# Perceiver layer on eight cores: batch 0's attention scores in fp32 from 64-row tiles, without its slots of bf16 parts

## The chip, the cores and the metric

One Trainium2 chip, eight cores, each working on four of the 32 batches with the same program and no exchange. The metric is the device time in microseconds of the slowest core; the profile is one execution, read on its slowest core (core 5).

## What is computed

```python
x   = x + xattn(layernorm(x), ctx)   # 64 queries, 1601 keys of ctx, 16 heads of 8
x   = x + attn(layernorm(x))         # self-attention over 64 tokens, LoRA on q and v
x   = x + ffn(layernorm(x))          # 8 experts (128 -> 512 -> 128), top 2, SiLU gate
# xattn: q = xq@Wq.T+bq; k = c@Wk.T+bk; v = c@Wv.T+bv; softmax(q k^T / sqrt(8)) v @ Wo.T
```

Everything is fp32 in the reference. x is (32, 64, 128), ctx (32, 1601, 128).

## The kernel before

A core has four batches `b`; heads come in eight pairs, a pair in one matmul's 128 query columns (2 heads x 64 queries), and pairs in two groups `g` of four. A unit is (b, g); there are eight, 0 to 7, in order.

In a unit, attention goes twice over the scores. S1 makes them with queries on the output rows, in chunks of about 400 keys (`CUTS`): 4 pairs x 4 chunks are 16 matmuls, each read by VectorE with one maximum (`chunk_max`). `split_max` forms the negated row maxima, splits them into three bf16 parts, and `max_to_rows` turns these into a row in PSUM, which ScalarE copies (`rows`) into rows 96 to 98 of `Qst`. S2 makes the scores again, keys on the output rows, 13 tiles `m` of 128 keys, maxima already subtracted through those three rows; ScalarE takes the exponential into `P` (`exp`), and `av` multiplies by V in four tiles of 32 columns. Row sums come from columns of ones in V.

For S2 (and S1 of batches 1 to 3) scores are bf16 matmuls of 96 rows: six slots of 16 rows, in which high, middle and low bf16 parts of K and Q are paired (`K_PART`, `Q_PART`). K of a batch is one fp32 matmul a chunk (`k_chunk`), copied with its bias (`k_in`); then come the high part, the rest, the middle part and the low part (`k_high`, `k_rest`, `k_middle`, `k_low`; for batches 0 and 1 on ScalarE and POOL, for 2 and 3 on POOL and VectorE), and twelve DMAs a batch from SP move the parts into `Kst` (`k_slots`). `Kst` and `Kpart` have two buffers.

Batch 0's S1 is fp32 already, as it comes before slots exist: `K0` holds its K in 32-row blocks (a block is a pair of each group), and S1 is a 32-row tile of the array (`first_k_chunk`, `s1` with b == 0). Its S2 is from slots like all others. So in the front TensorE makes K of batch 0 twice (`K0` and slots), K of batch 1, S1 of unit 0 and eight of the sixteen S1 chunks of unit 1, and V of batch 0.

Within a unit the order on each engine is written out by tables, indexed by unit and tile: `S1_AT` (S1 of later units behind each S2 tile; `S1_AHEAD` says how many chunks of a unit come during the one before the last), `K_AT`, `KMID_AT`, `V_AT`, `AV_AT`, `M_AT` (maxima of the next unit), `L_AT` (products of self-attention's weights), `STAGE_AT` (stages of self-attention of batches 0 and 1). TensorE runs them in the order of `step`: S2, S1, K, V, AV, row of maxima. Dummy matmuls (`KEEP`) follow the first four S2 tiles. PSUM: banks 3 to 5 are S2's (`S2_BANKS` = 3), 6 AV's, 7 is shared (`psM`, used in the order of `uses`), 0 to 2 (in front also 6 and 7) S1's.

After unit 7 come self-attention of batches 2 and 3 and the experts.

Of the kernel before, what the change touches and what calls it, by code (L numbers as in the profile page):

```python
# [15 lines left out]
ALU = mybir.AluOpType  # L16
# [5 lines left out]
B = B_ALL // CORES  # L22
# [26 lines left out]
S1_AT = [[0, 4, 0, 4, 0, 0, 0, 0, 0, 0, 0, 0, 0],  # L49
# [7 lines left out]

S1_AHEAD = {1: 8, 2: 0, 3: 5, 4: 5, 5: 11, 6: 8, 7: 10}
M_AT = [10, 10, 10, 9, 5, 9, 7]
K_AT = {(0, 1): 0, (0, 4): 1, (0, 6): 2, (0, 9): 3}  # L60
KMID_AT = {(0, 6): 0, (0, 12): 1, (1, 1): 2, (1, 4): 3}

K_AT_FIRST = {(0, 7): 0, (0, 8): 1, (0, 9): 2, (0, 11): 3}
KMID_AT_FIRST = {(0, 11): 0, (1, 0): 1, (1, 2): 2, (1, 8): 3}
KEEP = {0: 5, 1: 5, 2: 5, 3: 5}
KEEP_LAST = 24
K1_MID_AT = {1: 0, 3: 1, 6: 2, 8: 3}
V_AT = [{0: 0, 2: 1, 6: 2, 9: 3}, {2: 0, 4: 1, 6: 2, 7: 3}, {0: 0, 3: 1, 5: 2, 7: 3}, {}]
# [11 lines left out]
AV_AT = {5: range(0, 4), 9: range(4, 9), MT + 1: range(9, MT)}  # L80
READ_OUT_AT = 3
# [15 lines left out]
N_FILLS = 6  # L97
# [11 lines left out]
STAGE_AT = {'turn': 8, 'q': 10, 'k': 11, 'v': 14, 's0': 17, 's1': 19, 'w0': 27, 'w1': 30, 'values': 31, 'project': 34}  # L109
# [18 lines left out]
FIRST = [("ident", 128), ("WqT0", 128), ("WkT0", 128), ("bq0", 1), ("bk0", 1), ("block_heads", 2 * GROUPS)]  # L128
# [11 lines left out]
def column(pack, name):  # L140
# [10 lines left out]
    "cross": (128, width(CROSS)),  # L151
# [57 lines left out]

def uses():  # L210
# [23 lines left out]
IN_FRONT = [("k0", 0, 0), ("k0", 0, 1), ("k", 0, 0), ("k", 0, 1), ("k0", 0, 2), ("k", 0, 2), ("k0", 0, 3), ("k", 0, 3)]  # L234
IN_FRONT += [("k", 1, c) for c in range(NCUT)] + [("v", 0, 0), ("m", 0, 0)] + [("v", 0, c) for c in range(1, NV)]
# [9 lines left out]
def perceiver(nc, t, out):  # L245
# [41 lines left out]
    with ctx:  # L287
# [111 lines left out]
        def k_bank(b, c):  # L399
            return psM if b >= 2 else ps[:, front_bank("k", b, c), :]  # L400
# [4 lines left out]
        def rest_of(b, c):  # L405
            return (Krest if b else Krest0)[:, c, 0:CUTS[c][1]]
# [6 lines left out]
        base_in = sem("base_in")  # L413
        cross_in = sem("cross_in")
# [114 lines left out]
        def _(sp):  # L529
# [65 lines left out]
            sp.wait_ge(qst_done, GROUPS * B)  # L595
# [9 lines left out]
        def _(pool):  # L605
# [19 lines left out]
            def k_high(b, c):  # L625
# [58 lines left out]

            for b in range(B):
                for c in range(NCUT):
                    if b + 2 < B:
                        k_high(b + 2, c)
                    if c == HC - 1 and b:
                        divide(b - 1, 1)  # L690
                    if b + 2 < B:
                        k_low(b + 2, c)
                if b == B // TILES:
                    inverse_deviations(pool, 1)
# [1035 lines left out]
```

## Time and profile before

| | us |
|---|---|
| median of 3 runs (203.96 to 205.75) | 204.62 |
| profiled execution | 204.58 |
| its span on core 5 (cores: 200.4 to 202.6) | 202.6 |
| TensorE busy (share of the span) | 189.6 (94%) |
| VectorE busy | 149.7 (74%) |
| ScalarE busy | 109.4 (54%) |
| POOL busy | 59.2 (29%) |

Busy time of TensorE is the union of modelled matmul spans, in which short idle times vanish; a stretch is better judged by the starts of its matmuls. A fp32 matmul leaves two records. The S2 matmuls start at 30.04 (unit 0), 46.15, 62.06, 77.78, 93.20, 104.87, 120.40 and 133.39 us (unit 7), the last at 141.6.

### The profile page before, as it was taken

How to read it: one execution, taken by the hardware profiler on the slowest of the kernel's cores; microseconds unless marked ns; L12 is line 12 of the kernel's file. 1: busy time of each engine (PE TensorE's matmuls, PEld its weight loads, DVE VectorE, ACT ScalarE, POOL GpSimd, SP SyncE). 2: the span in 40 equal slices, each digit the busy share in tenths (PEclk: the TensorE clock that was granted, in tenths of full speed). 3: DMA queues.
4: the chain of work that ended last, by engine and by line, in shares of the span. 5: the costliest groups of instructions: out<-in, count | busy, mean ns of one | idle time of the engine just before them, and what ended most of it. 6: DMA issues, size and time to landing. Idle time of an engine off the chain costs nothing.

```text
span 202.6 us, 5927 instructions; the slowest of 8 cores (200.4 to 202.6 us)
## 1 busy us (share of the span) xinstructions
PE 189.6 (94%) x2384; PEld 149.2 (74%) x2384; DVE 149.7 (74%) x383; ACT 109.4 (54%) x219; POOL 59.2 (29%) x94
## 2 busy tenths in 40 slices
PE   8799999779899999999999999999999999999994
PEld 8443566447565766876888777788898889899993
DVE  6847879403999799988988887837687585777563
ACT  2538857766546765677667658777412434222220
POOL 8845808476402254420013000130022040400000
PEclk9999999999999999999999999999999999999999
DMA  6832589969944989359892191000000000000000
GB/s 131 235 140 78 120 143 289 215 156 210 185 175 107 213 172 291 126 117 217 168 317 94 32 349 39 0 3 3 5 2 0 3 0 3 0 16 0 0 3 15
DMA packets 7057, 22.15 MB, mean 109 GB/s; under 512 B 1123, under 2 KB 2659, under 8 KB 6643
## 3 DMA queue, kind: packets, MB, share of 16 engines
q1 hardware_dynamic: 6886, 21.57, 41.4%
q8 instruction: 19, 0.31, 0.6%
q10 hardware_dynamic: 144, 0.20, 0.4%
q14 instruction: 8, 0.07, 0.2%
HBM read 11.32 MB, written 0.13 MB: 57 GB/s over the span
## 4 chain that ended last, share of the span: by engine, by line
PE 73%; DVE 16%; issue 4%; ACT 3%; POOL 2%; ACTq 0%; POOLq 0%; DVEq 0%
PE ps L842 11%; PE ps L1044 11%; PE ps L825 10%; PE ps L1057 6%; DVE mxc L1398 6%; PE ps L798 6%; PE ps L771 5%; PE ps L792 5%; PE ps L758 4%; PE ps L997 3%; PE ps L747 2%; PE ps L976 2%; PE ps L852 2%; DVE Kst L1323 1%; POOL P L681 1%
## 5 line engine op out<-in xcount | busy, mean ns | idle before, releaser
L1398 DVE TENSOR_REDUCE mxc<-ps 128x1 f32<-128x400 f32 (+2 forms) x128 | 65.1, 563 | 14.3 <-PE ps L798 10.0
L1172 ACT ACTIVATE P<-ps 128x512 f32<-128x512 f32 x104 | 58.1, 599 | 23.4 <-PE ps L825 23.2
L825 PE MATMUL ps<-Qst,Kst 99*128 99x128 bf16 x416 | 37.3, 220 | 0.5 <-ACT V L1163 0.5
L825 PEld LDWEIGHTS ps<-Qst,Kst 99*128 99x128 bf16 x416 | 27.3, 98 | 12.1 <-issue 6.5
L842 PE MATMUL ps<-P,V 128*32 128x128 f32 (+1 forms) x832 | 27.9, 275 | 0.6 <-issue 0.6
L798 PE MATMUL ps<-Kst,Qst 96*128 96x400 bf16 (+2 forms) x96 | 26.5, 334 | 1.6 <-DVE mxc L1398 1.0
L842 PEld LDWEIGHTS ps<-P,V 128*32 128x32 f32 (+1 forms) x832 | 21.2, 109 | 5.8 <-issue 2.9
L1286 ACT ACTIVATE sil<-ps 128x512 f32<-128x512 f32 x16 | 9.5, 596 | 25.2 <-PE ps L1044 25.1
L621 POOL TENSOR_TENSOR Kpart<-Krest,Kpart 128x400 bf16<-128x400 f32 (+2 forms) x12 | 11.2, 932 | 23.5 <-DVE Kpart L1384 16.2
L1057 PE MATMUL ps<-W2T_sb,hT 128*128 128x128 f32 x128 | 17.3, 279 | 0.3 <-DVE hT L1599 0.3
L1044 PE MATMUL ps<-xnT,W3T_sb 128*128 128x128 f32 x128 | 17.1, 277 | 0.0
L1044 PE MATMUL ps<-xnT,W1T_sb 128*128 128x128 f32 x128 | 17.1, 276 | 0.0
L1594 DVE SCALAR_TENSOR_TENSOR sil<-sil,ps 128x512 f32<-128x512 f32 x16 | 11.0, 685 | 7.9 <-ACT sil L1286 7.8
L645 POOL TENSOR_TENSOR On<-O,den 128x128 f32<-128x128 f32 x8 | 3.7, 456 | 44.4 <-DVE den L1423 44.3
L1057 PEld LDWEIGHTS ps<-W2T_sb,hT 128*128 128x128 f32 x128 | 15.6, 192 | 0.7 <-DVE hT L1599 0.5
L1044 PEld LDWEIGHTS ps<-xnT,W3T_sb 128*128 128x128 f32 x128 | 15.6, 192 | 0.2 <-issue 0.2
L1044 PEld LDWEIGHTS ps<-xnT,W1T_sb 128*128 128x128 f32 x128 | 15.6, 192 | 0.1
L798 PEld LDWEIGHTS ps<-Kst,Qst 96*128 96x128 bf16 x96 | 8.5, 97 | 5.6 <-DVE mxc L1398 4.1
L1163 ACT ACTIVATE V<-ps 128x512 f32<-128x512 f32 (+1 forms) x16 | 8.2, 516 | 7.7 <-PE ps L771 7.6
L1599 DVE SCALAR_TENSOR_TENSOR hT<-sil,ps 128x512 f32<-128x512 f32 x16 | 11.0, 687 | 1.4 <-DVE sil L1594 0.9
L771 PEld LDWEIGHTS ps<-cross_sb,ctxT_sb 128*128 128x128 f32 (+1 forms) x78 | 9.6, 187 | 2.2 <-ACT V L1163 0.8
L771 PE MATMUL ps<-cross_sb,ctxT_sb 128*128 128x128 f32 (+1 forms) x78 | 10.8, 279 | 0.2 <-ACT Krest L1141 0.2
(157 smaller groups left out, 271.1 us busy)
## 6 DMA issues: line engine op xcount, KB each, us to landing
Kst<-Kpart SPq DMA_DIRECT2D x48, 200.1 KB, 4.5
W3T_sb<-in_W3T SPq DMA_DIRECT2D x1, 2048.0 KB, 11.9
W1T_sb<-in_W1T SPq DMA_DIRECT2D x1, 2048.0 KB, 10.9
W2T_sb<-in_W2T SPq DMA_DIRECT2D x1, 2048.0 KB, 10.6
ctxT_sb<-in_ctxT SPq DMA_DIRECT2D x2, 800.5 KB, 8.3
W1T_sb<-in_ctxT SPq DMA_DIRECT2D x1, 800.5 KB, 8.0
self_sb<-in_self SPq DMA_DIRECT2D x1, 779.0 KB, 6.0
cross_sb<-in_cross SPq DMA_DIRECT2D x1, 448.0 KB, 10.6
```

Source lines behind the costliest of these rows:

```text
L621: nc.gpsimd.tensor_tensor(Kpart[:, b % 2, 2, at:at + w], rest_of(b, c), Kpart[:, b % 2, 1, at:at + w], ALU.subtract).then_inc(klo_done, 1)
L771: last = mm(v_bank(b, c)[0:w, 128 * (m - VT * c):128 * (m - VT * c) + 128], ctx_of[b][:, 128 * m:128 * m + w], of_cross("WvT"), start=True ...
L792: mm(to, Q0[block, g, :], K0[block, at:at + w], start=True, stop=True).then_inc(s1_done, 1)
L798: mm(to, Qst[0:ROWS, b, g, j, :], Kst[0:ROWS, b % 2, GP * g + j, at:at + w], start=True, stop=True).then_inc(s1_done, 1)
L825: last = mm(psS2[:, n % S2_BANKS, 128 * j:128 * j + 128], Kst[0:ROWS + 3, b % 2, GP * g + j, 128 * m:128 * m + 128], Qst[0:ROWS + 3, b, g, ...
L842: last = mm(psO[32 * j:32 * j + 32, 0:128], V[0:w, b % 2, m, GP * g + j, :], P[0:w, n % P_SLOTS, 128 * j:128 * j + 128], start=(m == 0), s ...
L1044: last = mm(ps[:, 1 + 2 * which + n % 2, w * i:w * i + w], W[:, e, 128 * m:128 * m + 128], xnT[:, tokens], start=True, stop=True)
L1057: last = mm(ps[:, 5 + j % 2, 128 * k:128 * k + 128], hT[:, j % 2, at:at + 128], W2T[:, e, m, :], start=(m == 0), stop=(m == HT - 1))
L1172: nc.scalar.activation(P[:, n % P_SLOTS, :], psS2[:, n % S2_BANKS, :], ACT.Exp).then_inc(exp_done, 1)
L1398: v.tensor_reduce(mxc[:, g, j, c:c + 1], ps[:, s1_bank(number), 0:CUTS[c][1]], AX.X, ALU.max)\
L1594: v.scalar_tensor_tensor(sil[:, n % 2, :], sil[:, n % 2, :], 1.0, ps[:, 1 + n % 2, :], ALU.add, ALU.mult)\
L1599: v.scalar_tensor_tensor(hT[:, j % 2, w * at:w * at + 512], sil[:, n % 2, :], 0.5, ps[:, 3 + n % 2, :], ALU.mult, ALU.mult).then_inc(h_don ...
```

## The change

Batch 0 no longer has slots. `K0` and `Q0` get a copy for each group, in which a 32-row block holds one pair: row 0 is one in K (from the bias) and the negated maximum in Q, rows 1 to 16 the pair's channels. Q has two "sides" (pair 0 or 1 of two neighbouring blocks), with the other pair's rows zero, so that a 64-row tile of the array (`first_s2`) makes one pair's scores, halves of the array making two pairs at once, into two banks. A pair of key tiles shares the two banks, and `first_exp` reads both, 256 columns of each tile at a time. The row of maxima is now two fp32 matmuls (`max_to_rows` with b == 0), and VectorE adds it to `Q0` (`first_rows`). S1 of batch 0 stays in 32-row tiles.

K of batch 1, made in front before, is made in unit 0 by the path of batches 2 and 3 (POOL high part and rest, VectorE middle, POOL low). POOL's work is placed by tables too. `KEEP` is gone. In front, S1 of unit 1 has four chunks, not eight. All tables are new. Core of the diff:

```diff
-S1_AT = [[0, 4, 0, 4, 0, 0, 0, 0, 0, 0, 0, 0, 0],
-         [0, 0, 3, 0, 3, 0, 6, 2, 3, 1, 0, 2, 1],
+S1_AT = [[2, 1, 0, 2, 3, 0, 0, 2, 0, 1, 1, 0, 0],
+         [0, 0, 3, 2, 2, 2, 1, 0, 3, 2, 2, 1, 1],
...
-S1_AHEAD = {1: 8, 2: 0, 3: 5, 4: 5, 5: 11, 6: 8, 7: 10}
-KEEP = {0: 5, 1: 5, 2: 5, 3: 5}
+S1_AHEAD = {1: 4, 2: 0, 3: 3, 4: 4, 5: 10, 6: 9, 7: 12}
+K_AT = {(0, 0, 1): (1, 0), (0, 0, 2): (1, 1), (0, 0, 4): (1, 2), (0, 0, 8): (1, 3), (0, 0, 12): (2, 0), (0, 1, 3): (2, 1), (0, 1, 7): (2, 2), (0, 1, 9): (2, 3), (1, 0, 0): (3, 0), (1, 0, 3): (3, 1), (1, 0, 4): (3, 2), (1, 1, 0): (3, 3)}
+KMID_AT = {(0, 0, 6): (1, 0), (0, 0, 7): (1, 1), (0, 0, 9): (1, 2), (0, 0, 11): (1, 3), (0, 1, 5): (2, 0), (0, 1, 8): (2, 1), (0, 1, 10): (2, 2), (0, 1, 12): (2, 3), (1, 0, 10): (3, 0), (1, 1, 1): (3, 1), (1, 1, 3): (3, 2), (1, 1, 6): (3, 3)}
-L_AT = {(1, 0, 0): 0, (1, 1, 12): 1, (2, 0, 3): 2, (2, 0, 7): 3}
+V_AT = [{0: 0, 1: 1, 6: 2, 10: 3}, {3: 0, 4: 1, 5: 2, 6: 3}, {1: 0, 3: 1, 5: 2, 6: 3}, {}]
+L_AT = {(0, 1, 12): 0, (1, 1, 12): 1, (2, 0, 3): 2, (2, 0, 10): 3}
-AV_AT = {5: range(0, 4), 9: range(4, 9), MT + 1: range(9, MT)}
+AV_AT = {6: range(0, 5), 10: range(5, 10), MT + 1: range(10, MT)}
...
+            def first_s2(g, tiles):
+                if tiles[0] == 0:
+                    pe.wait_ge(max_rows, g + 1)
+                    pe.wait_ge(k0_done, NCUT * (g + 1))
...
+                n = SCORE[0, g, tiles[0], 0]
+                wait(pe, exp_done, n + 2 - S2_BANKS)
+                for k, m in enumerate(tiles):
+                    for side in range(2):
+                        for half in range(2):
+                            rows = slice(64 * half, 64 * half + 64)
+                            at = 256 * k + 128 * side
+                            last = mm(psS2[:, (n + half) % S2_BANKS, at:at + 128], K0[rows, g, 128 * m:128 * m + 128],
+                                      Q0[rows, g, side, :], start=True, stop=True)
...
+            first_s1(0)
+            first_k_chunk(0, 2)
+            first_k_chunk(0, 3)
+            first_s1(1)
+            first_k_chunk(1, 0)
             v_chunk(0, 0)
+            first_s1(2)
+            first_k_chunk(1, 1)
+            v_chunk(0, 1)
+            first_s1(3)
+            first_k_chunk(1, 2)
+            v_chunk(0, 2)
+            first_k_chunk(1, 3)
+            v_chunk(0, 3)
             pe.wait_ge(made, 2)
             max_to_rows(0, 0)
...
+            def first_exp(g, tiles):
+                k = SCORE[0, g, tiles[0], 0]
+                act.wait_ge(s2_done, k + 2)
...
+                for half in range(2):
+                    nc.scalar.activation(P[:, at:at + count, 256 * half:256 * half + 256],
+                                         psS2[:, (k + half) % S2_BANKS, 0:256 * count]
+                                         .rearrange("p (t q) -> p t q", t=count), ACT.Exp).then_inc(exp_done, 1)
...
+            def first_rows(g):
+                dve.wait_ge(bank_full, USE["m", 0, g] + 1)
+                dve.wait_ge(q0_done, g + 1)
+                low = psM[:, 0:256].rearrange("p (s q) -> p s q", s=2)
+                v.tensor_tensor(Q0[:, g], Q0[:, g], low, ALU.add).then_inc(max_rows, 1)
...
+            sp.wait_ge(khi2_done, NCUT)
+            k_slots(1, 0, (0,))
+            sp.wait_ge(kmid2_done, NCUT)
+            k_slots(1, 0, (1,))
+            sp.wait_ge(klo_done, NCUT)
+            k_slots(1, 0, (2,))
+            k_slots(1, 1)
```

The first pack of weights grows from 390 to 520 columns (Wq and biases for both groups), `WkT01` is a DMA of its own, and SP issues cross ahead of ctx 1. Self-attention's projection moves from tile 34 to tile 35 of its own count, and the norm behind it from 35 to 36 and 38.

## Rows read from the trace of the kernel before

**Rows 1.** The page's first part: busy us of each engine, its share, its instructions.
```profile
PE 189.6 (94%) x2384; PEld 149.2 (74%) x2384; DVE 149.7 (74%) x383; ACT 109.4 (54%) x219; POOL 59.2 (29%) x94
```

**Rows 2.** Busy time by stretch, units 0 to 3; then clock, DMA share, GB/s.
```profile
30.04:46.15 16.11, 13.53 (x173) 8.79 (x173) 7.88 (x21) 11.83 (x25) 11.19 (x13) 1.00 0.87 221
46.15:62.06 15.91, 14.60 (x211) 10.78 (x208) 12.58 (x33) 9.61 (x20) 5.89 (x9) 1.00 0.72 169
62.06:77.78 15.72, 15.15 (x200) 10.04 (x200) 14.04 (x38) 10.38 (x20) 4.80 (x7) 1.00 0.83 191
77.78:93.20 15.42, 14.98 (x213) 11.12 (x211) 13.98 (x37) 10.38 (x20) 6.12 (x8) 1.00 0.61 168
```

**Rows 3.** Of these, VectorE's busy time in the maxima of S1 (L1398), units 2, 3.
```profile
62.06:77.78 15.72, 9.22 (x19) 1.00 0.83 191
77.78:93.20 15.42, 10.85 (x22) 1.00 0.61 168
```

**Rows 4.** TensorE's waits, 30.04 to 62.06 us: in total, times, longest.
```profile
PE ps L758 <- ACT Krest L1141: 1.4, 2, 0.9
PE ps L798 <- DVE mxc L1398: 0.7, 2, 0.5
PE ps L758 <- ACT Qst L1178: 0.7, 1, 0.7
```

**Rows 5.** Timeline of TensorE, front: start, duration, line, operands, records, idle before.
```profile
17.31 0.95 PE L792 MATMUL ps<-W3T_sb 32*128 32x400 f32 x8
18.20 0.94 PE L747 MATMUL ps<-ctxT_sb,first_sb 128*128 128x399 f32 x2
...
20.74 2.96 PE L758 MATMUL ps<-ctxT_sb,base_sb 128*128 128x402 f32 x8
23.54 1.05 PE L771 MATMUL ps<-cross_sb,ctxT_sb 128*128 128x128 f32 x8
24.92 0.38 PE L807 MATMUL ps<-identb,nmp 128*3 128x128 bf16 x4 [0.33 <-DVE nmp L1413]
...
28.10 1.12 PE L792 MATMUL ps<-W3T_sb 32*128 32x400 f32 x8
29.15 0.43 PE L771 MATMUL ps<-cross_sb,ctxT_sb 128*65 128x128 f32 x2
```

**Rows 6.** Timeline of TensorE in units 0 and 1.
```profile
30.04 0.38 PE L825 MATMUL ps<-Qst,Kst 99*128 99x128 bf16 x4 [0.45 <-ACT V L1163]
30.26 0.44 PE L921 MATMUL ps<-warm 128*128 128x128 bf16 x5
30.54 0.39 PE L825 MATMUL ps<-Qst,Kst 99*128 99x128 bf16 x4
...
42.22 1.30 PE L842 MATMUL ps<-P,V 128*32 128x128 f32 x40
43.45 0.40 PE L825 MATMUL ps<-Qst,Kst 99*128 99x128 bf16 x4
...
49.34 0.68 PE L798 MATMUL ps<-Kst,Qst 96*128 96x402 bf16 x3
```

**Rows 7.** The chain that ended last, a piece among the experts: start, us, what.
```profile
178.13 3.57 PE ps L1044 x32
```

**Rows 8.** Timelines of ScalarE, POOL and SP's queue; last, landing of the slots' DMAs.
```profile
38.59 0.59 ACT L1172 ACTIVATE P<-ps 128x512 f32<-128x512 f32 x1
...
19.07 0.95 POOL L621 TENSOR_TENSOR Kpart<-W3T_sb,Kpart 128x402 bf16<-128x402 f32 x1 [1.66 <-ACT Kpart L1154]
...
44.79 0.52 POOL L635 CAST Kpart<-Krest 128x400 bf16<-128x400 f32 x1
...
61.90 10.78 SPq L551 DMA_DIRECT2D Kst<-Kpart x12
...
DMA to landing us min/median/max: 2.7/4.5/8.4
```

More of the change, by code:

```diff
@@ L96 @@
 BLOCKS = 4
-N_FILLS = 6
+N_FILLS = 8
 WARM = 40
@@ L207, in s1_before, with scores_by @@
     return max((i + 1 for i in range(n) if s1_bank(i) == bank), default=0)
+SCORES = [(b, g, tiles[0], half) for b in range(B) for g in range(GROUPS) for tiles in tiles_of(b, g)
+          for half in range(1 if b else 2)]
+SCORE = {s: n for n, s in enumerate(SCORES)}
+def scores_by(b, g, m):
+    first = next(tiles[0] for tiles in tiles_of(b, g) if m in tiles)
+    return max(n for s, n in SCORE.items() if s[:3] == (b, g, first)) + 1
 def uses():
@@ L683, in weights, with step @@
                 pool.wait_ge(c_norm, n + 1)
-            for b in range(B):
[L686 to L694, printed above, removed]
-                if b == B - 1:
-                    for n in range(2):
-                        weights(n)
-                divide(b, 0)
+            def step(b, g):
+                prev = neighbour(b, g, -1)
+                for m in range(MT):
+                    tile = late(b, g, m)
+                    if tile == NORM_AT[1][0]:
+                        inverse_deviations(pool, 1)
+                    if m == DIVIDE_AT and there(*prev):
+                        divide(*prev)
+                    if (b, g, m) in K_AT:
+                        k_high(*K_AT[b, g, m])
+                    if (b, g, m) in KMID_AT:
+                        k_low(*KMID_AT[b, g, m])
+                    for n, at in enumerate(SUM_AT.values()):
+                        if at == tile:
+                            weights(n)
+            for b in range(B):
+                for g in range(GROUPS):
+                    step(b, g)
             divide(B - 1, 1)
@@ L931, in step @@
                 for m in range(MT):
-                    s2(b, g, m)
-                    if unit(b, g) == 0:
-                        keep_busy(KEEP.get(m, 0), psM)
+                    if b:
+                        s2(b, g, m)
+                    for tiles in tiles_of(b, g):
+                        if b == 0 and m == tiles[0]:
+                            first_s2(g, tiles)
                     for _ in range(s1_at(b, g)[m]):
                         s1(*todo.pop(0))
-                    if (c := k_at(b, g, m)) is not None:
-                        k_chunk(b + 2, c)
+                    if (b, g, m) in K_AT:
+                        k_chunk(*K_AT[b, g, m])
                     if g == 1 and m in V_AT[b]:
@@ L1404, in split_max @@
                 dve.wait_ge(max_done, S1_NUMBER[b, g, UC - 1] + 1)
+                if b == 0:
+                    dve.wait_ge(pads, 1)
+                    for side in range(2):
+                        last = v.tensor_reduce(nmx[:, side, 32 * side:32 * side + 65:64], mxc[:, g, side:GP:2, :], AX.X,
+                                               ALU.max, negate=True)
+                    last.then_inc(nm_chain, 5)
+                    return
                 v.tensor_reduce(nmf[:, g, :], mxc[:, g, :, :], AX.X, ALU.max, negate=True).then_inc(nm_chain, 1)
@@ L1713 @@
     same |= {
+        "WkT01": parts["WkT01"],
         "W1T": a[ff + "w1"].transpose(2, 0, 1), "W3T": a[ff + "w3"].transpose(2, 0, 1),
```

325 lines of the change are left out of this document (142 added, 183 removed), and 10 rows, old and new, of the table S1_AT.

## The prediction, made before the changed kernel had run

> **What bounds the kernel now.** I read the page's totals first [rows 1]: TensorE is busy 94% of the span, VectorE 74%. Its PE figure is modelled and a share is an average, so I cut the span at the first S2 matmul of each unit of attention (30.04, 46.15, 62.06, 77.78 us) and read busy times by stretch [rows 2]. The front takes 30.04 us; units 0 and 1 (batch 0, the part that is changed) take 16.11 and 15.91 us, and units 2 and 3 15.72 and 15.42. In unit 0 VectorE is busy only 7.88 us, so it bounds nothing there; in units 2 and 3 it is busy 14.04 and 13.98 us, of which 9.2 and 10.9 are the maxima of S1 [rows 3]. The reader is to see two regimes: batch 0 has room on every engine, while from unit 2 on VectorE has 1.7 and 1.4 us to spare.
>
> What stops TensorE between 30 and 62 us is small pieces: 1.4 us for ScalarE's copies of K, 0.7 for maxima, 0.7 for the row of maxima [rows 4]. Behind each of the first four S2 tiles come five dummy matmuls, 0.28 us a time (30.26 to 30.54) [rows 6]. So batch 0 is not bound by TensorE's work today. Added up by the prices below, that work is: 26 S2 tiles at 0.23 us (30.04 to 30.26 for one) 5.9, 20 dummies 1.1, S1 of unit 1 2.1, four K chunks 2.8, V 2.9, 22 AV tiles 4.9, 21 bf16 S1 3.6, changes of shape some 3; together about 26.3 of 32.0 us. Room for 5.7 us.
>
> **Unit prices.** A matmul of 128 fp32 columns takes 0.223 us (32 records, i.e. 16 matmuls, in 3.57 us) [rows 7]. An AV tile, four 32-column tiles side by side, takes the same: five in 1.23 us (42.22 to 43.45), so tiles of the array do run at once [rows 6]. Four 32-row S1 matmuls of 400 columns, 17.31 to 18.20, take 0.89 us together, where one K chunk of 128 rows takes 0.70 (four in 2.80, 20.74 to 23.54). The extra 0.2 us is what it costs to change the array's shape (128 rows, 32, 64, or 32 columns). A second reading: from 18.20 to 20.74 come two K chunks and one S1 group, 2.54 us where three at 0.70 are 2.10, so two changes cost 0.44 [rows 5]. The Trainium skill (TensorEngine Tiling (Array Packing), "Key Properties") says that changing the tiling mode drains the engine; the trace agrees that shape changes are not free. By that rule every 64-row group pays (the sum below), without it the sum would be some 6 us less, which is my faster rival.
>
> **The front: what is removed and added.** Gone: the four K chunks of batch 1 (2.80 us), one S1 group of unit 1 (28.10 to 29.15: 1.05), and the wait for the last V copy (0.45) [rows 5, 6]. K of batch 0 for the slots (four chunks) is replaced by K0 of group 1 (four chunks): nothing. Added: a second query projection, about 0.3. That gives 30.04 - 2.80 - 1.05 - 0.45 + 0.3 = 26.0; the maxima's row needs one VectorE operation and no split into three bf16 parts (today TensorE waits 0.33 us for that split). I take 25.7 us for the first S2, 4.3 earlier. Bounds: 25.0 if the whole chain hides, 26.5 if maxima come later, as K0, V and S1 now alternate.
>
> The slots' own work for batch 0 is dropped: ScalarE's high and middle parts, POOL's rests and low parts at 0.95 us each, twelve DMAs that take SP 0.9 us each (10.78 for twelve) [rows 8]. I price that at nothing more, since no TensorE wait of the front, save those counted, names it [rows 5]. The first pack is larger by a third and WkT01 is one DMA more, but cross moves ahead of ctx 1: nothing, up to 0.3.
>
> **Units 0 and 1: what is added.** One S2 tile becomes four 64-row matmuls, two halves of the array at once, in turn for two sides: 2 x 0.223 = 0.45 us for 0.23 today. No row shows 64-row tiles; the nearest are the 32-row ones, which run four at once. Bounds: 0.45 (halves side by side) and 0.89 (one after another); I take 0.45. Summed from the first S2 to unit 2:
> S2 26 x 0.446 = 11.6; a change of shape into each of 14 S2 groups, 14 x 0.2 = 2.8; S1 of unit 1, now 12 chunks in six groups (3, 2, 3, 2, 1, 1) between other shapes, 6 x 0.89 = 5.3, though a group is not full; K eight chunks (four of batch 1 moved in, four of batch 2) 8 x 0.70 = 5.6; V 13 x 0.223 = 2.9; AV 23 x 0.223 = 5.1; 19 bf16 S1 at 0.17 = 3.2; rows of maxima 0.8; the first weights product, moved from unit 2 to the end of unit 1, 1.0; some 12 other changes of shape, into K, V and AV, at 0.15 = 1.8. The sum is 40.1 us, dummies gone. TensorE is now the bound of batch 0: the two exponentials of a pair (0.6 us each [rows 8]) lie beside S1, K and AV, and with three banks the next pair starts once the first of them is done.
>
> **The moved stall.** K of batch 1 is now made in unit 0. Its last chunk comes on TensorE at tile 8: 25.7 plus five pairs of S2 5.5, four S1 groups 3.6, four K chunks 2.8, five AV tiles 1.1 and changes 0.8 is 39.5 us. It is copied (0.6), gets high part and rest on POOL (0.52 + 0.95), the middle on VectorE behind `first_rows(1)` (about 45) and the low part (0.95). SP then issues two slots of the middle and one of the low part (0.9 us each; the three of the high part went before), and they land 4.5 us after the issue [rows 8]: about 51 to 52 us. Queued behind that on TensorE: S1 of unit 2 at tile 2 of unit 1 (about 50.4: 6.3 us for the rest of unit 0 and 4.6 for the first three S2 tiles, two V chunks and three AV tiles) and, as the engine is in order, all of unit 1. I price the wait at 1.0 us, and 0.2 for the first S1 of unit 1, which waits for banks; bounds 0 and 3.5. Today S1 of unit 2 starts at 49.34 [rows 6].
>
> So unit 2 starts at 25.7 + 40.1 + 1.2 = 67.0 us, 4.9 later than 62.06. The weights product is then done (-1.0), but only three chunks of unit 3 are ahead instead of five (+0.5: VectorE's 0.49 each bounds it from above by 1.0). From there the 79 us to the end of attention and the experts hold the same operations in another order: 0. (Near the end of unit 7 the self-attention's projection moves one tile back, ahead of a stretch that dummies fill today: 0 to 0.5, I take 0.) Sum: +4.4 us. Its base is the profiled execution, 204.58 us (span 202.6 on its slowest core and 2.0 around it), and the median of the runs is 204.62: 209.0 us.
>
> **The rivals.**
> 1. *Changes of shape are hidden* (faster). The next group's weights may load while the last one streams. Against it: the 0.2 us of [rows 5] is there at each change. Without it, 14 S2 groups (2.8), six S1 groups (1.2) and the 12 others (1.8) lose 5.8 us; with the waits of 1.2 gone too, 7.0: 202.0. It decides where no more than 0.6 us of those 7.0 is left. Chance 0.14.
> 2. *Later units give it back* (same). Units 2 and 3 last 15.7 and 15.4 us with VectorE at 14.0 [rows 2]; tables laid anew may squeeze them to VectorE's own time: 1.7 + 1.4 = 3.1 us back, 205.9. Against it: VectorE's work there is as large as before, with two more maxima. Chance 0.21.
> 3. *Slots of batch 1 come later than I think*. A wait of 3.5 instead of 1.0 us at S1 of unit 2: 211.5; for it speak landings up to 8.4 us [rows 8]. It decides once the landing is past 53 us. Chance 0.12.
> 4. *The halves run one after another*: 26 x 0.446 = 11.6 us more, 220.6. Against it, the four 32-row tiles of [rows 5]. Chance 0.05.
> My forecast has the remaining 0.48, with its own range 207 to 211.
>
> **The numbers.** 1% is 2.0 us, about what can be told from no change. Faster than 202.6: rival 1 and a sliver of rival 2, 0.15. Between 202.6 and 206.6: most of rival 2 and the low edge of the forecast, 0.23. Slower: 0.62. The range, 204 to 213, leaves out rivals 1 and 4: 2 in 10.
>
> **What would show it.** Right: first S2 near 25.7, unit 1's near 45.5, unit 2's near 67; the four records of a 64-row group starting in twos, 0.11 us apart by pass; gaps of about 0.1 us ahead of and 0.1 in such a group; TensorE busy nearly throughout batch 0 with hardly a wait for ScalarE. Wrong: unit 2 before 64 us (work cheaper or hidden), or units 2 to 5 clearly under their 58.3 us of today, or S2 of a pair well over 1.1 us.

## The result, and the profile after

The changed kernel takes 216.64 us (median of four runs, 216.13 to 216.97) against 204.57 us for the kernel before beside it (203.96 to 205.75): a ratio of 1.059 (95% interval 1.056 to 1.063). The prediction was 209.0 us, range 204 to 213. The direction was right, the size was not: 12.1 us slower instead of 4.4, outside the range. Some executions of any kernel here run slower as a whole, with one die's cores at a lower clock; times and ratios leave them out.

The profiled run took 216.97 us, with a span of 215.2 us on its slowest core, core 6. The first part of its page, which answers to [rows 1]:

```profile
PE 199.3 (93%) x2470; PEld 155.7 (72%) x2470; DVE 150.3 (70%) x381; ACT 102.6 (48%) x203; POOL 54.6 (25%) x92
```

TensorE has 9.7 us more work by this count, ScalarE and POOL have less, VectorE the same. So the time is TensorE's. Where it went is read by stage. Between the profiled cores (core 5 before, core 6 after) the stages, cut at the first S2 of each unit, compare thus:

| stage | before, core 5 | after, core 6 | difference | predicted |
|---|---|---|---|---|
| front | 30.04 | 24.42 | -5.6 | -4.3 |
| unit 0 | 16.11 | 20.66 | +4.6 | +9.3 for both |
| unit 1 | 15.91 | 22.76 | +6.9 | |
| unit 2 | 15.72 | 14.62 | -1.1 | -0.5 |
| units 3 to 7 | 67.3 | 73.5 | +6.2 | 0 |
| experts to end | 57.4 | 59.2 | +1.8 | 0 |

The spans differ by 12.6 us (202.6 and 215.2), and the stages add up to that but for rounding. The table already shows the failure: at the first S2 of unit 2 the prediction was 0.8 us off (67.0 predicted, 67.84 measured), and 7.9 us came from where it had put nothing.

**Batch 0.** TensorE's timeline of the changed kernel, core 6, in batch 0 (columns as in [rows 5]):

```profile
24.42 1.16 PE L837 MATMUL ps<-W3T_sb 64*128 64x128 f32 x16
26.19 0.95 PE L782 MATMUL ps<-W3T_sb 32*128 32x400 f32 x6 [0.61 <-DVE mxc L1412]
27.07 0.94 PE L748 MATMUL ps<-ctxT_sb,base_sb 128*128 128x402 f32 x2
27.94 1.16 PE L837 MATMUL ps<-W3T_sb 64*128 64x128 f32 x16
29.03 0.94 PE L748 MATMUL ps<-ctxT_sb,base_sb 128*128 128x400 f32 x2
...
65.13 0.38 PE L803 MATMUL ps<-identb,nmp 128*3 128x128 bf16 x4 [1.14 <-DVE nmp L1434]
65.44 1.16 PE L837 MATMUL ps<-W3T_sb 64*128 64x128 f32 x16
```

A pair of S2 tiles takes 1.09 us from its start to that of the next group (27.94 to 29.03), its changes of shape in it: four times 0.223 is 0.89, and 0.2 is left, as predicted. The first pair, at 24.42, begins 1.3 us earlier than predicted. All waits of TensorE in batch 0, on core 5, whose clock stays at 1.00 throughout (first S2 at 22.7, unit 2 at 66.5):

```profile
PE ps L803 <- DVE nmp L1434: 1.1, 1, 1.1
PE ps L782 <- DVE mxc L1412: 0.6, 1, 0.6
PE ps L788 <- DVE mxc L1412: 0.4, 1, 0.4
PE ps L788 <- issue: 0.3, 1, 0.3
```

These are 2.4 us of 43.8. Not one is for ScalarE. The 0.3 us that the view can't give a releaser ("issue") stand before the first S1 that reads the slots of batch 1 and are taken as the wait for them. What stops TensorE longest is the row of maxima for unit 2, which waits for VectorE at the end of unit 1.

**Units 3 to 7.** Two cores at full clock make the fairest pair: core 0 before (units 3 to 7 from 75.6 to 143.0 us) and core 5 after (unit 2 from 66.5, units 3 to 7 from 81.1 to 153.0). Busy times by stretch, columns as in [rows 2], first core 0 before:

```profile
27.90:59.90 32.00, 28.11 (x379) 19.55 (x379) 20.43 (x54) 21.42 (x44) 17.06 (x21) 1.00 0.77 184
75.60:143.00 67.40, 66.27 (x1136) 52.75 (x1133) 53.70 (x149) 45.85 (x94) 12.18 (x23) 1.00 0.39 116
```

and core 5 after (batch 0, then unit 2, then units 3 to 7; the first two lines are units 0 and 1):

```profile
22.74:43.40 20.66, 20.05 (x226) 12.35 (x222) 11.21 (x27) 9.33 (x18) 9.34 (x12) 1.00 0.27 79
43.40:66.50 23.10, 21.32 (x271) 15.77 (x271) 13.54 (x31) 12.11 (x24) 9.48 (x13) 1.00 0.36 82
...
66.50:81.10 14.60, 13.83 (x193) 9.03 (x193) 13.53 (x38) 8.94 (x17) 6.65 (x9) 1.00 0.79 168
81.10:153.00 71.90, 68.45 (x1130) 52.56 (x1127) 54.94 (x150) 46.88 (x95) 10.83 (x21) 1.00 0.43 124
```

As many matmuls as before (1130 and 1136 records) take 4.5 us more: TensorE idles 3.4 us where it idled 1.1, and is counted busy 2.2 us more. They are not quite the same ones: one K chunk of batch 3 (0.67 us), made in unit 2 before, now lies at the start of unit 3 (`K_AT`), which is part of what unit 2 gave back. The waits of TensorE in units 3 to 7 on that core:

```profile
PE ps L803 <- DVE nmp L1434: 0.9, 1, 0.9
PE ps L705 <- DVE xn L1354: 0.5, 1, 0.5
PE ps L1011 <- ACT V L1233: 0.4, 1, 0.4
PE ps L864 <- ACT Qst L1192: 0.4, 1, 0.4
PE ps L1038 <- DVE O L1526: 0.3, 1, 0.3
```

Before, on core 0, this view has 0.8 us in all. The longest wait after lies in unit 5, where the row of maxima is now asked for at key tile 6 (`M_AT[5]`, 9 before). Unit 5 is also the unit that grew most, from 15.5 to 17.9 us; the others of the five changed by 1.0, 0.5, -0.3 and 0.9 us.

**The slowest core.** Core 6 takes 73.5 us for units 3 to 7, 1.6 us more than core 5. Busy times by stretch, core 6:

```profile
132.00:134.00 2.00, 1.53 (x36) 1.30 (x36) 1.83 (x9) 1.12 (x4) 0.00 (x0) 0.97 0.00 0
134.00:140.00 6.00, 5.93 (x107) 4.86 (x107) 2.69 (x7) 3.55 (x7) 0.00 (x0) 0.73 0.01 3
```

A mean granted clock of 0.73 over 6 us is 3.2 us at the lower level (1.2 GHz), which gives 1.6 us less work. TensorE had been busy three quarters of the 2 us before it. The stretch lies in unit 6, which on core 5 before (120.40 to 133.39 us) is all at 1.00. Cores 3 and 7 after have the same fall; cores 0, 1, 2, 4 and 5 run the same order without it, so the order makes it possible and doesn't settle it. The traces of all the kernels here bear that out: with the changed kernel's order of units 3 to 7, 10 of 48 cores have this fall in unit 6, and with the order of before (whole, or put back from unit 2 or 3 on) none of 56. Nor is the fall needed for the time: in the second of the four runs of the changed kernel (216.13 us) the slowest core ended at 214.3 us with a mean granted clock of 1.000.

Behind attention the last addition on VectorE ends at 211.45 us (211.10 + 0.35 in the chain that ended last) and the span at 215.2, 3.7 us later; before it was 200.57 and 202.6, 2.0 us. This isn't common to the cores after: core 5 has 2.0 us there too (208.42 and 210.4), and five of the eight take the 57.4 us of before from the experts to the end.

### The profile page after: what moved, and what is told of

Read it like the earlier page. It is cut to its first block, busy times and chain, and to the rows that moved or that the text cites. A ratio compares the mean times of both kernels' runs of the same rounds, so it can differ in the third digit from the quotient of the medians.

```text
span 215.2 us, 6051 instructions; the slowest of 8 cores (210.4 to 215.2 us)
## 1 busy us (share of the span) xinstructions
PE 199.3 (93%) x2470; PEld 155.7 (72%) x2470; DVE 150.3 (70%) x381; ACT 102.6 (48%) x203; POOL 54.6 (25%) x92
## 4 chain that ended last, share of the span: by engine, by line
PE 71%; DVE 16%; issue 4%; POOL 3%; DMA 2%; ACT 2%; ACTq 0%; POOLq 0%; DVEq 0%
PE ps L1058 10%; PE ps L854 10%; DVE mxc L1412 7%; PE ps L816 7%; PE ps L1071 6%; PE ps L837 6%; PE ps L788 5%; PE ps L782 5%; PE ps L748 4%; PE ps L761 4%; PE ps L740 3%; PE ps L1011 2%; DMA x_all<-in_x 2%; PE ps L990 2%; PE ps L864 2%
## 5 line engine op out<-in xcount | busy, mean ns | idle before, releaser
L1174 ACT ACTIVATE P<-ps 128x512 f32<-128x512 f32 x78 | 43.6, 599 | 21.4 <-PE ps L816 18.5
L854 PE MATMUL ps<-P,V 128*32 128x128 f32 (+1 forms) x832 | 28.7, 282 | 0.0
L816 PE MATMUL ps<-Qst,Kst 99*128 99x128 bf16 x312 | 28.1, 223 | 0.1
L788 PE MATMUL ps<-Kst,Qst 96*128 96x400 bf16 (+2 forms) x96 | 25.5, 334 | 1.5 <-DVE mxc L1412 0.7
L816 PEld LDWEIGHTS ps<-Qst,Kst 99*128 99x128 bf16 x312 | 20.8, 99 | 8.0 <-issue 3.6
L854 PEld LDWEIGHTS ps<-P,V 128*32 128x32 f32 (+1 forms) x832 | 22.0, 112 | 4.7 <-issue 2.7
L1184 ACT ACTIVATE P<-ps 128x512 f32<-128x512 f32 (+1 forms) x28 | 14.3, 564 | 16.9 <-PE ps L837 10.5
L837 PEld LDWEIGHTS ps<-W3T_sb 64*128 64x128 f32 x208 | 12.7, 187 | 5.6 <-ACT P L1184 3.1
L1071 PEld LDWEIGHTS ps<-W2T_sb,hT 128*128 128x128 f32 x128 | 15.5, 192 | 0.7 <-DVE hT L1623 0.5
L837 PE MATMUL ps<-W3T_sb 64*128 64x128 f32 x208 | 15.4, 286 | 0.0
L621 POOL TENSOR_TENSOR Kpart<-Krest,Kpart 128x400 bf16<-128x400 f32 (+2 forms) x12 | 11.2, 934 | 14.8 <-DVE Kpart L1396 14.6
L635 POOL CAST Kpart<-Krest 128x400 bf16<-128x400 f32 (+2 forms) x12 | 6.3, 529 | 31.8 <-ACT Krest L1155 31.7
## 6 DMA issues: line engine op xcount, KB each, us to landing
W1T_sb<-in_W1T SPq DMA_DIRECT2D x1, 2048.0 KB, 11.6
W1T_sb<-in_ctxT SPq DMA_DIRECT2D x1, 800.5 KB, 11.8
```

The source lines that it names most:

```text
L621: nc.gpsimd.tensor_tensor(Kpart[:, b % 2, 2, at:at + w], rest_of(b, c), Kpart[:, b % 2, 1, at:at + w], ALU.subtract).then_inc(klo_done, 1)
L788: mm(to, Qst[0:ROWS, b, g, j, :], Kst[0:ROWS, b % 2, GP * g + j, at:at + w], start=True, stop=True).then_inc(s1_done, 1)
L816: last = mm(psS2[:, n % S2_BANKS, 128 * j:128 * j + 128], Kst[0:ROWS + 3, b % 2, GP * g + j, 128 * m:128 * m + 128], Qst[0:ROWS + 3, b, g, ...
L837: last = mm(psS2[:, (n + half) % S2_BANKS, at:at + 128], K0[rows, g, 128 * m:128 * m + 128], Q0[rows, g, side, :], start=True, stop=True)
L854: last = mm(psO[32 * j:32 * j + 32, 0:128], V[0:w, b % 2, m, GP * g + j, :], P[0:w, n % P_SLOTS, 128 * j:128 * j + 128], start=(m == 0), s ...
L1071: last = mm(ps[:, 5 + j % 2, 128 * k:128 * k + 128], hT[:, j % 2, at:at + 128], W2T[:, e, m, :], start=(m == 0), stop=(m == HT - 1))
```

## The experiments

Four of the runs (the tables of before from unit 3 on, S1 in four groups, the later row of maxima, all mends together) are from another chip than the other seven. The kernel before took 203.1 to 206.1 us on it and 204.1 to 207.2 on the other, so differences of under 1 us between the two sets say nothing.

**One part alone: K of batch 1 into unit 0.** The kernel before with K of batch 1 made in unit 0, by the changed kernel's table; S2 of batch 0 stays in bf16 with its slots.

```diff
-K_AT_FIRST = {(0, 7): 0, (0, 8): 1, (0, 9): 2, (0, 11): 3}
-KEEP = {0: 5, 1: 5, 2: 5, 3: 5}
+K_AT = {(0, 0, 1): (1, 0), (0, 0, 2): (1, 1), (0, 0, 4): (1, 2), (0, 0, 8): (1, 3), (0, 0, 12): (2, 0),
+        (0, 1, 3): (2, 1), (0, 1, 7): (2, 2), (0, 1, 9): (2, 3), ...
+KEEP = {0: 5}
-IN_FRONT += [("k", 1, c) for c in range(NCUT)] + [("v", 0, 0), ("m", 0, 0)] + [("v", 0, c) for c in range(1, NV)]
+IN_FRONT += [("v", 0, 0), ("m", 0, 0)] + [("v", 0, c) for c in range(1, NV)]
```

> The kernel before with one part of the change: K of batch 1 is made in unit 0 (POOL high part and rest, VectorE middle), with the changed kernel's places for it, and dummies only behind the first S2 tile. Batch 0 keeps its slots, its bf16 S2 and eight S1 chunks of unit 1 in front. Theory A (the fp32 S2 of batch 0 is what costs, and the moved K fits in): the front shrinks by the four K chunks, 2.8 us; unit 0 had 5.7 us of room and takes them for 0 to 2.5, so 202 to 204.5 us. Rival B (the later K of batch 1 and its late slots cost): S1 of unit 2 waits for slots, units 0 and 1 grow by more than the 2.8, 206 us or more.

Measured: 219.29 us, ratio 1.068 (1.059 to 1.076), slower than the full change. TensorE's timeline, core 6, in the front and in unit 1:

```profile
22.77 0.59 PE L800 MATMUL ps<-identb,nmp 128*3 128x128 bf16 x4 [3.02 <-DVE nmp L1396]
...
46.81 0.40 PE L818 MATMUL ps<-Qst,Kst 99*128 99x128 bf16 x4
50.15 1.17 PE L791 MATMUL ps<-Kst,Qst 96*128 96x402 bf16 x3 [2.94 <-issue]
51.11 1.92 PE L764 MATMUL ps<-cross_sb,ctxT_sb 128*128 128x128 f32 x8
```

S1 of unit 2 waits 2.94 us for the slots of batch 1 (8.8 us on core 7, the slowest); the granted clock of core 6 is 0.83 on average from 50 to 60 us. The front did not get shorter: the first S2 starts at 29.2 to 30.6 us on seven cores and at 33.8 on one (27.9 to 30.0 before). In front, TensorE now waits 3.02 us for the row of maxima, where it waited 0.33 [rows 5]: the four K chunks of batch 1 (2.8 us) had filled the time in which VectorE makes that row. So rival 3 of the prediction is a real mechanism. That the slow fp32 unit 0 (20.7 us, 14.4 here) covers it in the changed kernel fits the two waits (0.3 and 2.9 us), though this kernel differs in its front too. The parts of the change can't be priced one by one.

**The order of later units.** The changed kernel with the tables of the kernel before, once from unit 2 on, once from unit 3 on. The edit of the second, cut to its main lines (the first also takes back unit 2's row of `S1_AT`, its AV, K of batch 3 and the places of two sums):

```diff
-         [3, 0, 3, 0, 3, 3, 2, 2, 2, 2, 1, 0, 1],
-         [1, 2, 2, 0, 1, 0, 0, 3, 0, 0, 2, 3, 1],
-         [3, 0, 1, 0, 1, 0, 3, 1, 2, 3, 1, 1, 3],
+         [4, 1, 3, 2, 1, 1, 1, 3, 0, 2, 3, 1, 1],
+         [1, 1, 1, 2, 1, 1, 1, 1, 0, 1, 1, 2, 0],
+         [2, 2, 1, 1, 1, 1, 1, 1, 2, 0, 2, 3, 1],
...
-M_AT = [10, 10, 10, 7, 7, 6, 10]
+M_AT = [10, 10, 10, 9, 5, 9, 7]
-STAGE_AT = {'turn': 8, 'q': 9, 'k': 10, 'v': 14, 's0': 16, 's1': 21, 'w0': 27, 'w1': 30, 'values': 34, 'project': 35}
+STAGE_AT = {'turn': 8, 'q': 10, 'k': 11, 'v': 14, 's0': 17, 's1': 19, 'w0': 27, 'w1': 30, 'values': 31, 'project': 34}
...
+AV_LATER = {5: range(0, 4), 9: range(4, 9), MT + 1: range(9, MT)}
```

From unit 2 on:

> The changed kernel with the tables of the kernel before for everything from unit 2 on (S1, maxima rows, K and middle parts of batch 3, V, AV, stages of self-attention, its norms and exponentials); two S1 chunks more in unit 2, as only three of unit 3 are ahead. Batch 0 is untouched. Between quiet cores of the two kernels (changed core 5, before core 0) units 3 to 7 are longer by 0.9, 0.6, 2.3, -0.3 and 1.0 us, 4.5 in all. Theory A (the new tables cause these): they go away, some 4 us less than the changed kernel: 212 to 213 us. Rival B (the state at the start of unit 2, with less done ahead, causes them): within 1 us of the changed kernel's 216.6.

Measured: 216.02 us, nearly as slow as the changed kernel. But units 3 to 7 are back at their times of before, 67.3 us on core 5, and it is unit 2 that takes 18.6 to 20.2 us instead of 14.6. Busy times of units 3 to 7, core 5:

```profile
86.40:153.72 67.32, 66.19 (x1135) 52.72 (x1132) 53.41 (x148) 45.85 (x94) 9.31 (x19) 1.00 0.38 111
```

TensorE's timeline in unit 2, core 5:

```profile
68.54 0.39 PE L817 MATMUL ps<-Qst,Kst 99*128 99x128 bf16 x4
70.73 1.30 PE L789 MATMUL ps<-Kst,Qst 96*128 96x400 bf16 x3 [1.80 <-DVE mxc L1413]
```

The old table asks for S1 of unit 3 when VectorE is still behind with the maxima. The three matmuls at 70.73 then take 1.14 us to the next group, where three took 0.51 at 68.03: they start 0.48 us apart, as VectorE's maxima do. Behind that wait the clock falls as well, to 0.74 on average from 70.7 to 75 us. Unit 2, with less done ahead of it, needs its new table. From unit 3 on:

> As the run with the later tables of before, but unit 2 keeps the changed kernel's order, and only from unit 3 on the tables of the kernel before are used (one S1 chunk more in unit 3). In that run units 3 to 7 came back to the lengths of before (15.4, 11.7, 15.5, 13.0, 11.7 us), and unit 2 lost it again: 18.6 us for 14.6, with a wait of 1.8 us for maxima and a stretch at half clock. Theory A (the order from unit 3 on costs 4.5 us, and unit 2 lost it through its own order): units 3 to 7 as before, unit 2 at 14.6, the whole 211 to 212.5 us. Rival B (with less done ahead the tables of before stall wherever they begin): unit 3 grows by 2 us or more, the whole 214 us or more.

Measured: 212.95 us, 3.7 less than the changed kernel. Unit 2 and units 3 to 7 on core 6, busy times by stretch:

```profile
67.80:82.40 14.60, 13.84 (x193) 9.03 (x193) 13.53 (x38) 8.94 (x17) 6.66 (x9) 1.00 0.79 181
82.40:151.00 68.60, 66.91 (x1130) 53.03 (x1127) 54.23 (x150) 46.32 (x95) 10.82 (x21) 1.00 0.44 128
```

The 71.9 us are 68.6, with the same 1130 records; unit 2 is not touched. Of the 1.2 us that remain over the 67.4 of before, half is in unit 3, which keeps the K chunk and one S1 chunk more, and half in unit 7. So the order from unit 3 on, all its tables together, is what the prediction put at 0. Which of them costs how much wasn't taken apart.

**What fp32 S2 itself costs.** One side of each S2 as bf16 zeros: two of a tile's four 64-row matmuls become cheap (the output is not the reference's).

```diff
+                            left, right = (warm[rows, :],) * 2 if side else (K0[rows, g, 128 * m:128 * m + 128],
+                                                                             Q0[rows, g, side, :])
-                            last = mm(psS2[:, (n + half) % S2_BANKS, at:at + 128], K0[rows, g, 128 * m:128 * m + 128],
-                                      Q0[rows, g, side, :], start=True, stop=True)
+                            last = mm(psS2[:, (n + half) % S2_BANKS, at:at + 128], left, right, start=True, stop=True)
```

> The changed kernel, but in batch 0's S2 the matmuls of side 1 multiply zeros in bf16 (one pass, 0.056 us) in place of K0 and Q0 in fp32 (0.223 us), in the same 64-row tiles, banks and order; so batch 0's output is not the reference's. TensorE has 26 x 0.167 = 4.3 us less to do in units 0 and 1. Theory A (TensorE's work sets the length of batch 0): about 4 us less, 212 to 213 us. Rival B (exponentials, maxima or slots set it): under 1.5 us less.

Measured: 213.65 us, 3.0 less, between the two expectations. Units 0 and 1 take 42.0 us on core 7, 43.6 on the same core of the changed kernel: of 4.3 us of work taken away, 1.6 come back there (2.0 on core 0). TensorE's timeline, core 7:

```profile
45.95 0.86 PE L855 MATMUL ps<-P,V 128*32 128x128 f32 x24
47.95 0.67 PE L788 MATMUL ps<-Kst,Qst 96*128 96x402 bf16 x3 [1.13 <-issue]
```

Less work on TensorE brings up waits that the fp32 work had covered, the slots' first (0.3 us in the changed kernel, 1.1 here; all waits together 2.4 and 3.9). That explains 1.5 of the 2.7 us that didn't come back; the rest stays open. So TensorE's work bounds batch 0 only in part. The total fell by more than batch 0 did, but no core here has the fall of the clock in unit 6 that the slowest core of the changed kernel has.

**Pairs of S2 tiles.** Each tile by itself: 26 groups instead of 14.

```diff
-    return [(m, m + 1) for m in range(0, MT - 1, 2)] + [(MT - 1,)] if g == 0 else \
-        [(0,)] + [(m, m + 1) for m in range(1, MT, 2)]
+    return [(m,) for m in range(MT)]
```

> The changed kernel, but batch 0's S2 goes in groups of one key tile, not of two: 26 groups in place of 14, the same matmuls, twice as many exponentials of half the columns. Theory A (0.2 us for each change of the array's shape into a 64-row group, and as much out of it where another operation follows): 12 more groups, 2.4 to 4.8 us more, less where two single groups follow each other with nothing between: 218 to 221 us. Rival B (changes of shape are hidden, the length comes from the matmuls): within 1 us of 216.6.

Measured: 227.25 us, 10.6 more, well over what either side expected. TensorE's timeline, core 5:

```profile
33.97 0.71 PE L834 MATMUL ps<-W3T_sb 64*128 64x128 f32 x8
34.61 1.50 PE L779 MATMUL ps<-W3T_sb 32*128 32x400 f32 x6
...
38.13 0.71 PE L834 MATMUL ps<-W3T_sb 64*128 64x128 f32 x8 [0.51 <-ACT P L1181]
```

A single takes 0.64 us (33.97 to 34.61), 0.446 + 0.2: the same 0.2 us for a change as in a pair, read off a group of another size. 26 x 0.64 = 16.6 against 12 x 1.09 + 2 x 0.64 = 14.4 is 2.2 us. The rest comes with it: waits for exponentials, 0.5 us each, and a lower clock on some cores. On core 4, which keeps its clock, units 0 and 1 take 49.2 us, 5.4 more than on core 5 of the changed kernel, so the 2.2 us are less than half even there. The spans of two cores with their mean granted clock:

```profile
core 2: 226.0 us, clock 0.955
...
core 4: 218.5 us, clock 0.999
```

**S1 of unit 1 in four groups** instead of six, three chunks each.

```diff
-S1_AT = [[2, 1, 0, 2, 3, 0, 0, 2, 0, 1, 1, 0, 0],
+S1_AT = [[3, 0, 0, 3, 0, 3, 0, 0, 3, 0, 0, 0, 0],
```

> The changed kernel, with the twelve fp32 S1 chunks of unit 1 that lie in unit 0 in four groups of three (tiles 0, 3, 5, 8) and not in six (3, 2, 3, 2, 1, 1). 32-row tiles run side by side, so a group costs 0.87 us whatever its size. Theory A (TensorE's work and shape changes set unit 0): 1.7 us less in unit 0, 214.5 to 215.5. Rival B (maxima or exponentials set unit 0): nothing, 216.2 or more.

Measured: 215.18 us, 1.5 less; busy times of units 0 and 1, core 5:

```profile
22.70:41.80 19.10, 18.36 (x228) 11.69 (x224) 10.98 (x27) 9.33 (x18) 9.20 (x12) 1.00 0.30 82
41.80:65.10 23.30, 21.25 (x270) 15.71 (x269) 13.49 (x31) 12.12 (x24) 9.46 (x13) 1.00 0.43 91
```

Unit 0 is 1.6 us shorter (20.66 before this edit): two groups of 0.87 less. A group of 32-row matmuls costs the same with one chunk in it as with three: this group of the changed kernel, core 5, has one chunk and takes 0.86 us to the next, as against 0.88 for the three of the group at 26.19 above.

```profile
37.20 0.93 PE L782 MATMUL ps<-W3T_sb 32*128 32x399 f32 x2
38.06 1.16 PE L837 MATMUL ps<-W3T_sb 64*128 64x128 f32 x16
```

**The row of maxima one tile later** (`M_AT[1]` from 10 to 11), against its wait of 1.1 us.

> The changed kernel, with the row of maxima for unit 2 one tile later in unit 1 (behind tile 11, not 10). In the changed kernel TensorE waits 1.1 us there for VectorE's split of the maxima, with the next S2 pair behind it in order. Theory A: the wait lies behind that pair (1.09 us) and goes; unit 1 is 1.0 us shorter, 215.3 to 216. Rival B (the wait moves to the first S2 of unit 2, which needs that row): nothing.

Measured: 216.43 us, no difference. TensorE's timeline at the end of unit 1, core 3:

```profile
65.22 0.39 PE L803 MATMUL ps<-identb,nmp 128*3 128x128 bf16 x4
65.54 0.34 PE L788 MATMUL ps<-Kst,Qst 96*128 96x402 bf16 x1
66.84 0.49 PE L913 MATMUL ps<-cross_sb 128*128 128x128 f32 x2 [0.96 <-ACT Qst L1192]
```

The wait is gone from L803 and stands at L913, two groups on: the next product needs the bank that ScalarE empties only after it has copied that same row. It is the chain VectorE, TensorE, ScalarE that is late, not one wait in it.

**Where K of batch 1 is made, in the changed kernel.** The four chunks go back into the front, their high parts, middles and slots earlier.

```diff
-K_AT = {(0, 0, 1): (1, 0), (0, 0, 2): (1, 1), (0, 0, 4): (1, 2), (0, 0, 8): (1, 3), (0, 0, 12): (2, 0), ...
+K_AT = {(0, 0, 12): (2, 0), ...
+            for c in range(NCUT):
+                k_chunk(1, c)
```

> The changed kernel with one part undone: K of batch 1 is made in the front again, behind V of batch 0 (four chunks of 0.70 us without a change of shape between), its high parts and rests on POOL there, its middle and low parts in the first tiles of unit 0. S2 of batch 0 stays fp32. Theory A (only TensorE's work counts): the front is 2.7 us longer, unit 0 loses four chunks that each cost 0.87 there (3.5), unit 1 the 0.3 us it waits for slots: 1 us less, 215.2 to 216.2. Rival B (moving K of batch 1 was a cost of its own, as in the run that kept the slots): 3 us less or more, under 213.6.

Measured: 216.40 us, the same. Busy times of units 0 and 1, core 0:

```profile
27.10:44.80 17.70, 17.09 (x218) 11.53 (x214) 12.06 (x27) 7.17 (x14) 7.37 (x9) 1.00 0.53 125
44.80:67.60 22.80, 21.27 (x271) 15.73 (x270) 13.50 (x31) 12.12 (x24) 9.00 (x12) 1.00 0.09 20
```

First S2 at 27.1 instead of 24.4 (core 6), unit 0 2.9 us shorter. The shorter front is no gain in itself; the work that leaves the front comes back in unit 0 at the same price.

**All mends together**: four groups of S1, the later row of maxima, tables of before from unit 3.

> The three edits together: S1 in four groups, the row of maxima one tile later, the tables of before from unit 3 on. If they add up: 1.7 + 1.0 + 4.5 = 7.2 us less than the changed kernel's 216.6, 209.4 us; 208.5 to 211. If TensorE then meets the slots of batch 1 earlier than they land (1.1 us waited for them when S2 was made cheaper), 1 to 2 us of it stays: 211 to 212. Below 205 it would beat the kernel before, which I do not expect: the fp32 S2 and its shape changes stay.

Measured: 211.96 us, 4.7 less than the changed kernel; the mends alone gave 3.7, 1.5 and 0.2. Against the kernel before the ratio is 1.0275 (1.0145 to 1.0404). The time is in the second range expected, but not for its reason: core 6 waits 0.5 us for the slots. Core 6 ends at 207.3 us. Five others pay for a fall of the clock in unit 2; core 7 by stretch:

```profile
64.00:70.00 6.00, 5.04 (x28) 2.95 (x25) 4.95 (x15) 2.27 (x4) 1.84 (x2) 0.75 0.25 59
```

That fall goes with the later row of maxima: with the row at tile 11 of unit 1, 13 of 24 cores have it (1 with the later row alone, 5 here, 7 in the next run); with the same order of unit 2 and the row at tile 10 it is 2 of 48. The two other mends without the later row weren't run together.

With K of batch 1 back in the front as well:

> The run with all three edits (211.96), and K of batch 1 in the front. There unit 0 has become shorter and TensorE waits 0.5 us for the slots of batch 1. Theory A: as above, plus that wait: 1.3 us less, 210.2 to 211.2. It doesn't reach the kernel before, as 26 tiles of fp32 S2 with 14 changes of shape remain. Rival B: 208.5 or less.

Measured: 212.93 us, where 210.2 to 211.2 was expected. Core 4, with most of its time at full clock, ends at 206.1 us, the others, all with that fall in unit 2, at 208.0 to 210.5. No gain beyond 211.96.

**The kernel before without its 20 dummies** behind the first four S2 tiles, which the change also takes out.

```diff
-KEEP = {0: 5, 1: 5, 2: 5, 3: 5}
+KEEP = {}
```

> The kernel before without its 20 dummy matmuls in unit 0 (1.1 us of TensorE's time where it mostly waits). The changed kernel drops them too; its unit 0 is dense. Theory A (a sparse unit 0 lets the granted clock fall, as at 41 to 48 us in the run that kept the slots with K of batch 1 moved): some cores show a stretch at 1.2 GHz in unit 0, 1.5 to 4 us more, 206 to 209 us. Rival B (they only cost time): 0.5 to 1.1 us less, 203.5 to 204.1.

Measured: ratio 0.991 (0.985 to 0.998) against the kernel before, faster by under 1%; its profiled run took 203.98 us. Unit 0 on core 7 and on core 1, busy times by stretch, one core each:

```profile
27.89:43.40 15.51, 13.01 (x152) 8.07 (x153) 7.90 (x21) 11.80 (x25) 11.18 (x13) 1.00 0.91 216
...
28.60:45.30 16.70, 14.61 (x152) 9.22 (x153) 7.92 (x21) 11.93 (x24) 11.16 (x13) 0.90 0.85 197
```

At full clock unit 0 is 0.6 us shorter than the 16.1 us of before; on core 1, and on four others, the granted clock falls in it (0.90 on average) and it is 1.2 us longer than on core 7. So on those five it is 0.6 us longer than before. Both expectations named something that is there. No version of the changed kernel came below the kernel before.

## Why the prediction was wrong

The failed step is "from there the 79 us to the end of attention and the experts hold the same operations in another order: 0". It held +7.9 us on the profiled cores, of which:

- **The new order of units 3 to 7, +4.5 us** at full clock (67.4 to 71.9). Old tables bring these units back to 67.3 us (from unit 2 on) or 68.6 (from unit 3 on), and the second win back 3.7 us of the total (212.95). In the trace 2.3 of the 4.5 us are idle time of TensorE, the longest piece 0.9 us where the new tables ask for the row of maxima in unit 5 before VectorE is ready; 0.7 are the K chunk that came over from unit 2. How the rest divides isn't shown. Rival 2 had the sign the other way: it looked at how full VectorE was and argued that tables could only squeeze. What I should have asked is which of the operations in the new order are asked for sooner than their inputs are made.
- **A fall of the granted clock on three of the cores, +1.6 us** on the slowest of this execution. The prediction had no term for the clock. Where a kernel is timed by its slowest core, a fall on any core counts. But the run whose slowest core shows 1.000 took 216.13 us all the same, so the fall isn't a fixed part of the 12.1 us.
- **The end, +1.8 us**, nearly all between the last addition and the end of the span, and on core 6 more than on others. It isn't a cost of the new order, as five cores don't have it. What makes the output land later on core 6 stays open.

The other steps:

- **S2 at 0.446 us a tile, halves side by side, and 0.2 us for each change of shape: right.** 14 groups come to 14.4 us, the prediction's 11.6 + 2.8. Rivals 1 and 4 are out: in a pair (1.09 us) and in a single (0.64 us) the same 0.2 us remains over 0.446 a tile. The Trainium skill (TensorEngine Tiling (Array Packing), "Key Properties") says that a change of tiling mode drains the engine; by that rule every 64-row group pays, and the trace agrees with 0.2 us each.
- **S1 groups at 0.89 us however full: right** (0.87, and -1.6 us for two fewer).
- **Batch 0 as a sum: 41.3 predicted, 43.4 on core 6 and 43.8 on core 5.** On core 5 the waits are half of the difference: 2.4 us where 1.2 was allowed. Their names were wrong: the slots cost 0.3 (1.0 predicted) and the row of maxima 1.1 (none predicted). Some 1 us more is in the groups of K, V, AV and bf16 S1: they take 2.7 us over their unit prices, where 1.8 was allowed for changes of shape.
- **The front: 1.3 us better than predicted** (24.42 to 25.7), which hides most of that at unit 2's start; that unit 2's start came out within 0.8 us is in part luck. On the cores that lose least in front, one before and one after, the sum is plainer: the first S2 moves from 27.9 to 22.7 us (-5.2), batch 0 grows from 32.0 to 43.8 (+11.8), unit 2 gives 1.1 back, units 3 to 7 take 4.5: +10.0 us, and core 0's end goes from 200.4 to core 5's 210.4.
- **The moved K: nearly neutral, as predicted, but only with fp32 S2** (216.40 us with it back in the front, 216.64 without). With bf16 S2 the slots alone cost 2.9 us (core 6) to 8.8 (core 7), and the front gains nothing.

With these mends the kernel is still at 211.96 us. That what remains is the price of fp32 S2 and of S1's extra groups is argued from the sum of batch 0, not shown; whether other tables would do better is open.

## What to carry to other kernels

"The same operations in another order" is not a price of zero where an engine runs in order and another has little to spare: go through each moved request and compare its new time with that of its input, and if that isn't possible widen the range upward by a few per cent of the stretch. Price narrow matmuls by the group, not by the tile: the change of shape cost 0.2 us for four 64-row matmuls as for eight, and a group of 32-row ones cost the same with one chunk as with three, so collect them. And a stall that is covered by slow work can come back as soon as the work gets faster, so parts of a change that cover each other are to be priced together.

## What the runs showed of the hardware that was not expected

- On the same program some cores have a stretch of about 3 us at half the granted clock and others have none, at the same place in the order (134 to 140 us on core 6 at 0.73, none on core 5). It costs some 1.5 us each time. Where it falls goes with the order of the work: in unit 6 only with the new order (10 of 48 cores, none of 56 with the old one), in unit 0 of the kernel before only without its dummies (five of eight cores, none of the eight with them), in unit 2 mostly with the later row of maxima, and for longest with single S2 tiles (0.955 on average over a whole core). The kernel before isn't free of it: its core 4 is at 0.66 from 160 to 165 us, among the stages behind attention.
- Two 64-row fp32 matmuls of 128 columns on the two halves of the array take the time of one (0.446 us for four), each at the rate of a 128-row matmul.
- Taking away the 20 dummy matmuls changed the kernel before by under 1% (0.985 to 0.998): unit 0 gained 0.6 us at full clock, and on five cores a fall of the clock in it cost 1.2.
